# Taking the steps of an attention loop two at a time on TensorE

## The chip, the cores and the metric

The kernel runs on one core of a Trainium2 chip. A core has several engines that run their own programs side by side and meet through semaphores: TensorE (PE in the profile; PEld are its weight loads), VectorE (DVE), ScalarE (ACT), GpSimd (POOL), and SyncE (SP), which issues DMAs. The metric is the device time of one execution in microseconds (us), lower is better. Three timed runs of the kernel before took 3057.32 to 3058.01 us, median 3057.8.

## The reference

Eight images of 64 channels and 56 x 56 points (3136 tokens each) go through a convolution, an attention and a mixture of experts, each added to its input:

```python
x = x + _L0_conv_ref(_gn(x), L0_conv_weight)      # 3x3 convolution of the group-normed image
t = _to_tokens(x)
t = t + _L1_attn_ref(_ln_t(t), Wq, bq, Wk, bk, Wv, bv)   # one head of 64, softmax over 3136 keys
t = t + _L1_ffn_ref(_ln_t(t), gate_w, gate_b, w1, w2, w3) # 16 experts of 128, the best 2 per token
x = _from_tokens(t, x)
```

In the attention, `scores = q k / 8`, `attn = softmax(scores)`, `out = attn v`. In an expert, `hidden = silu(x w1) * (x w2)` and `out = hidden w3`.

## The kernel before

**Tiling.** An image's 3136 queries are cut into 7 chunks of 448 (`CHUNKS`, `CHUNK`), its keys into 25 tiles of 128 (`KEY_TILES`). The main loop goes over chunks; 8 images give 56 chunks of attention, and the same loop also runs the convolution of the next image ("pre"), what follows the attention for the chunk before ("post": residual, norm, gate, routing) and the experts of a chunk 11 places back. Chunk n is at position `c = n % 7` of its image. From n = 11 on the loop also carries experts: 5 pairs of expert tiles for a chunk, 2 pairs for an image's last one. After the 56 chunks a tail finishes the experts and the outputs without attention.

**Steps.** Each engine's `body` runs through the same 25 steps `i` of a chunk (L1401 on PE, L744 on ACT, L1077 on DVE), so the order on an engine is written out by hand; nothing is scheduled at run time.

- `scores(at, i)` (L1209) multiplies key tile i with the chunk's queries into one of two PSUM banks `ps_s`, in two passes (`q_a` at L1219, `q_b` at L1221). It waits until ACT's exponential (L749) has read the tile two back. ACT turns the scores into `prob`, of which there are 7 buffers.
- `maxima(n + 1, ...)` (L1181) works ahead for the next chunk: it multiplies a query tile of 112 with 448 keys into one of two banks `ps_m` (L1196), and DVE's `reduces` (L900, L903) takes the maximum of each row. Maximum m waits for the reduction of m - 2. There are 28 per chunk; the tables `MAXIMA` and `MAXIMA_ROUTING` (L73, L74; the second for c = 0) say how many belong to each step, and `max_reach` (L1490) adds them up. In a step, one maximum follows the score and the others follow `weigh`.
- `weigh` (L1224) multiplies four `prob` tiles with the values into `ps_o` (L1233), at steps 5, 9, 13, 17 and 21; the last five tiles of a chunk come at step 1 of the next.
- At step 23 `shift` (L1201) turns the maxima of the next chunk, which wait for DVE's `max_neg`, and ACT writes them into the queries' first row (L741); the next chunk's first score waits for that.

**Other work of a step.** `STEPS` (L57) lists it: on PE `conv` at 1, `tokens` at 3, `attended` at 4, `turned2` at 10, `gate` at 11, `turned` at 16; `queries` at 18 (17 for c = 0), `combined` at 2 and 21 in some chunks, the routing matmuls at 19 and 20 for c = 0. An expert pair g takes five steps (`EXPERT_STEPS`, L67): `fx` (PE transposes into bank `ps_z`, ACT evicts to `fxT`) at 3 + 4g, `hidden` (four passes into `ps_x`, weights addressed by a register; ACT takes a tanh) at 4 + 4g, `gated` (DVE, L1051 and L1055, writes `hid`) at 5 + 4g, `turn` (PE transposes `hid` into `ps_z`, ACT evicts to `hidT`, L721) at 6 + 4g, `down` (PE into `ps_x`, ACT evicts to `fy`, L727) at 7 + 4g. So at step 7 the `fx` of pair 1, which needs the bank of `turn`, stands ahead of the `down` of pair 0, which needs `hidT`. Both wait for ACT's eviction of the `turn` one step earlier. In the same way `gate` at 11 waits for the eviction of `turned2` at 10. `hidden` waits for the eviction of the last `down` (`bank_x`).

**DVE's order** in a step is: the reductions of this step's maxima, then the other work: the norms (`norm2a`, `norm2b`, `apply2` at 6, 7, 8, with a power on GpSimd in between, L621), `stats` at 9, `combine` (L1057) at 0 and 18 in some chunks, `gated`, and in chunks with c = 3 `route_experts` at 4, 5, 9, 13 and 17.

Of the kernel before, what the change touches and what calls it, by code (L numbers as in the profile page):

```python
# [78 lines left out]
KEY_TILES = -(-TOKENS // 128)  # L79
# [108 lines left out]
def expert_steps(at):  # L188

    if at.attends:  # L190
        return [(i, name, at, pair) for i, _, name, pair in EXPERT_STEPS
                if at.active("experts") and pair < at.pair_count()]
    steps, pairs = [], alone_pairs()
    here = [k for k, (mine, _) in enumerate(pairs) if mine.n == at.n]
    if here and here[-1] == len(pairs) - 1:
        here += [len(pairs) + k for k in range(3)]
    for place, k in enumerate(here):
        for name, behind in (("fx", 0), ("hidden", 1), ("gated", 1), ("down", 3), ("turn", 2)):
            if 0 <= k - behind < len(pairs):
                steps.append((1 + 4 * place, name) + pairs[k - behind])  # L200
    return steps
# [12 lines left out]
def build(nc, x, conv_w, wq, bq, wk, bk, wv, bv, gate_w, gate_b, w1, w2, w3, out):  # L214
# [11 lines left out]
    with ctx:  # L226
# [143 lines left out]
        def keys_of(p, c):  # L370

            k = key_tiles(p)
            if c < CHUNKS - 1:
                return [(0, CHUNK, k[:, c * PER:(c + 1) * PER, 0:TILE])]
            own = OWN * TILE
            return [(0, own, k[:, KEY_TILES - OWN:KEY_TILES, 0:TILE]), (own, CHUNK, k[:, 0:FILLED, TILE:128])]
# [800 lines left out]
        def _(pe):  # L1177
# [3 lines left out]
            def maxima(n, u, which):  # L1181

                for m in which:
                    if m == 0:
                        pe.wait_ge(s["qa_ready"], ONE + n + 1)
                    if m >= 2:

                        pe.wait_ge(s["max_red"], ONE + n * TILES + (m - 1))
                    kb, j = m // PER, m % PER
                    if m == 0 and n:  # L1190
                        pe.wait_ge(s["k_ready"], ONE + (u + 1) * CHUNKS - 1)
                    if m == TILES - PER or n == 0:

                        pe.wait_ge(s["k_ready"], ONE + u * CHUNKS + kb + 1)
                    for first, last, keys in keys_of(u % 2, kb):
                        done = t.matmul(ps_m[m % 2][0:TILE, first:last],  # L1196
                                        q_a[:, bass.ds(n % QUERIES, 1), j * TILE:(j + 1) * TILE].rearrange("p a c -> p (a c)"),
                                        keys, start=True, stop=True)
                    done.then_inc(s["max_done"], 1)
# [9 lines left out]
            def scores(at, i):  # L1209
                p = at.u % 2  # L1210
                if i == 0:
                    pe.wait_ge(s["shift_ready"], ONE + at.n + 1)
                    pe.wait_ge(s["q_ready"], ONE + at.n + 1)
                t_of = at.n * KEY_TILES + i
                if t_of >= 2:

                    pe.wait_ge(s["p_ready"], ONE + t_of - 1)
                keys, now = slice(i * 128, (i + 1) * 128), bass.ds(at.n % QUERIES, 1)
                t.matmul(ps_s[t_of % 2][:, 0:CHUNK], k_a[p][:, keys], q_a[:, now, :].rearrange("p a c -> p (a c)"),  # L1219
                         start=True, stop=False)  # L1220
                t.matmul(ps_s[t_of % 2][:, 0:CHUNK], k_a[p][:, keys], q_b[:, now, :].rearrange("p a c -> p (a c)"),  # L1221
                         start=False, stop=True).then_inc(s["s_done"], 1)

            def weigh(n, u, first):  # L1224

                if first == 0:

                    pe.wait_ge(s["z_ready"], ONE + n)
                    pe.wait_ge(s["given"], ONE + (u + 1) * (TILE // GIVEN) * 16)
                for i in range(first, KEY_TILES if first == LAST_GROUP else first + GROUP):  # L1230
                    pe.wait_ge(s["p_ready"], ONE + n * KEY_TILES + (i + 1))
                    side = 64 * (i % 2)
                    t.matmul(ps_o[side:side + CHANNELS, 0:CHUNK], v_s[u % 2][:, i, :], prob[(n * KEY_TILES + i) % PROBS][:],  # L1233
                             start=(i < 2), stop=(i >= KEY_TILES - 2)).then_inc(s["pv_done"], 1)
# [47 lines left out]
            def queries(n, u, c):  # L1282
                bank_y.take(("q_ready", n + 1))
                pe.wait_ge(s["k_ready"], ONE + n + 1)
                for first, last, keys in keys_of(u % 2, c):
                    t.matmul(ps_y[:, first:last], qk_hi[:], keys, start=True, stop=False)
                    done = t.matmul(ps_y[:, first:last], qk_lo[:], keys, start=False, stop=True)
                done.then_inc(s["q_done"], 1)
# [27 lines left out]
            def combined(k):  # L1316
                bank_y.take(("out_ready", k + 1))
                wait_apart(pe, s["c_ready"], ONE + k + 1)
                for j in range(PER):
                    last = t.transpose(ps_y[:, j * TILE:(j + 1) * TILE], t_out[:, j, :], ident[0:TILE, 0:TILE])  # L1320
                last.then_inc(s["c_t_done"], 1)
# [79 lines left out]
            def body(at):  # L1401

                pre, post = (at.index(n) for n in ("pre", "post"))
                if at.n <= ALL:
                    bank_x.readers = [("fy_ready", at.pairs_before())]
                    bank_z.readers = [("ht_ready", at.pairs_before()), ("xconv_ready", pre)]
                if at.n == ALL:
                    for bank in bank_h:
                        bank.readers = [("p_ready", ALL * KEY_TILES)]
                    for bank in (bank_turn, bank_down):  # L1410
                        bank.readers = [("max_red", ALL * TILES)]

                bank_y.readers = [] if at.attends and at.c else \
                    [("k_ready", pre), ("logit_used", post), ("out_ready", at.combined_before()),
                     ("rank_ready", min(max(at.u - (at.c == 0), 0), BATCHES)),
                     ("gn_var_ready", min(max(at.u + 2, 0), BATCHES))]
                routes = at.static and at.c == 0 and at.active("post")
                done = 0
                experts = expert_steps(at)
                for i in range(KEY_TILES):  # L1420
                    if at.attends:
                        scores(at, i)
                    reach = max_reach(at, i)
                    if at.ahead:
                        maxima(at.n + 1, at.next_u, range(done, min(done + 1, reach)))
                    first = i - 1 - GROUP
                    if i % GROUP == 1 and first >= 0 and at.attends:
                        weigh(at.n, at.u, first)
                    if i == 1 and at.active("post"):
                        weigh(at.index("post"), at.batch("post"), LAST_GROUP)  # L1430
                    if at.ahead:
                        maxima(at.n + 1, at.next_u, range(min(done + 1, reach), reach))
                        done = reach
                    if i == at.ask_at and at.asks:
                        queries(at.n + 2, *divmod(at.n + 2, CHUNKS))
                    for step, stage, name in STEPS:
                        if step == i and name in events and at.active(stage):
                            events[name](at)
                    for place, k in at.combines():
                        if i == COMBINED_AT[place]:  # L1440
                            combined(k)
                    for step, name, mine, pair in experts:
                        if step == i:
                            expert(mine, name, pair)
                    if i == SHIFT and at.ahead:
                        bank_y.take()
                        shift(at.n + 1)
                    if routes and i == 19:
                        route_total(at.batch("post"))
                    if routes and i == 20:  # L1450
                        route_rank(at.batch("post"))
# [33 lines left out]
            bank_y.take()  # L1485
            shift(0)
            iterations(body)


def max_reach(at, i):  # L1490

    return sum((MAXIMA if at.c else MAXIMA_ROUTING)[:i + 1])
# [21 lines left out]
```

## Time and profile before

| | before |
|---|---|
| timed runs, median of 3 | 3057.8 us |
| the profiled execution's own time | 3064.89 us |
| its span, first to last instruction | 3063.1 us |
| mean granted TensorE clock (of 2.4 GHz) | 0.949 |
| PE busy | 2610.8 us, 85% |
| DVE busy | 1922.5 us, 63% |
| ACT busy | 1318.7 us, 43% |
| POOL busy | 1013.3 us, 33% |

The page comes from one profiled execution. Instructions are named by line, engine and operation, with the tile written and the tiles read. "Idle before" is the time in which the engine stood still just ahead of an instruction, and behind the arrow stands what ended it. A matmul's length in the timeline is its latency; the next one starts before it ends, so what a matmul costs is read from the distance of two starts. ACT and DVE overlap a little in the same way. Times of the timelines are us from the span's start. The chunk most rows are taken from starts at 1606.39 and stands at position 4 of its image; a chunk of it has 25 scores, and a step is named by its score.

### The profile page before, as it was taken

Reading aid. Unit: us, or ns where it says so; the run is one execution under the profiler, and the core shown is the slowest. Engines: PE = TensorE matmul, PEld = TensorE weight load, DVE = VectorE, ACT = ScalarE, POOL = GpSimd, SP = SyncE. Lnnn points to the kernel's source line nnn. Section 1 sums busy time; section 2 is a strip of 40 time slices with the busy share of each in tenths; the row PEclk is TensorE's granted clock in tenths of the full one; section 3 lists DMA queues with packets and bytes.
Section 4 is the critical chain, followed back from the end, with each engine's and each line's share of the span. In section 5 each row is a group of like instructions: output and inputs, shape, how many; then the busy total and the mean of one; then the engine's idle time right before and its main releaser. Section 6 shows DMA issues by size and latency. Waiting matters only on the chain.

```text
span 3063.1 us, 46563 instructions
## 1 busy us (share of the span) xinstructions
PE 2610.8 (85%) x13913; PEld 1639.2 (54%) x13913; DVE 1922.5 (63%) x5340; ACT 1318.7 (43%) x2953; POOL 1013.3 (33%) x1089
## 2 busy tenths in 40 slices
PE   4799998999999999999999989999999989995460
PEld 2455555555556555555555555565556555554350
DVE  4576676766667676766676676767676666653231
ACT  1244443444445444444444544444444544452230
POOL 2022016000532245222532236222532245225556
PEclk8899999999999999999999999999999999997675
DMA  2133111111211122111211112121211111112232
GB/s 72 36 78 72 33 36 47 34 36 33 67 46 46 48 59 62 42 51 42 76 49 46 48 52 69 37 54 37 68 48 38 42 48 51 34 41 68 69 89 45
DMA packets 222524, 156.90 MB, mean 51 GB/s; under 512 B 98512, under 2 KB 212944, under 8 KB 222288
## 3 DMA queue, kind: packets, MB, share of 16 engines
q1 hardware_dynamic: 191120, 106.94, 13.0%
q0 software_dynamic: 31168, 46.98, 6.3%
q8 instruction: 128, 2.10, 0.3%
q14 instruction: 108, 0.88, 0.1%
HBM read 89.29 MB, written 63.83 MB: 50 GB/s over the span
## 4 chain that ended last, share of the span: by engine, by line
PE 50%; DVE 18%; issue 9%; POOL 8%; ACT 1%; DMA 1%; POOLq 0%; SPq 0%; DVEq 0%; ACTq 0%
PE ps_o L1233 13%; PE ps_m L1196 8%; PE ps_s L1219 6%; DVE max_part L903 5%; PE ps_s L1221 4%; POOL sorted_x L582 4%; PE ps_x L1377 4%; PE ps_z L1259 3%; PE ps_x L1392 3%; POOL got L603 2%; PE ps_z L1362 2%; PE ps_z L1385 2%; DVE hid L1055 2%; POOL ln_s L621 1%; DVE up L1051 1%
## 5 line engine op out<-in xcount | busy, mean ns | idle before, releaser
L903 DVE TENSOR_REDUCE max_part<-ps_m 112x1 f32<-112x448 f32 x1568 | 952.0, 620 | 688.6 <-PE ps_m L1196 673.8
L749 ACT ACTIVATE prob<-ps_s 128x448 f32<-128x448 f32 x1400 | 757.9, 543 | 923.5 <-PE ps_s L1221 910.5
L1196 PE MATMUL ps_m<-k_a,q_a 128*112 128x448 f32 (+2 forms) x1792 | 606.9, 370 | 46.2 <-DVE max_part L903 33.3
L1219 PE MATMUL ps_s<-q_a,k_a 128*128 128x448 f32 x1400 | 605.7, 433 | 27.0 <-ACT q_a L741 14.9
L1233 PE MATMUL ps_o<-prob,v_s 128*64 128x448 f32 x2800 | 624.4, 554 | 0.0
L603 POOL DMA_INDIRECT got<-sorted_y,slot x448 | 428.0, 955 | 371.9 <-DVE t_out L1069 205.4
L582 POOL DMA_INDIRECT sorted_x<-xn,slot x448 | 428.4, 956 | 269.4 <-issue 219.2
L1221 PE MATMUL ps_s<-q_b,k_a 128*128 128x448 f32 x1400 | 516.2, 369 | 0.0
L1196 PEld LDWEIGHTS ps_m<-k_a,q_a 128*112 128x112 f32 x1792 | 305.3, 177 | 237.7 <-DVE max_part L903 125.2
L1219 PEld LDWEIGHTS ps_s<-q_a,k_a 128*128 128x128 f32 x1400 | 267.2, 191 | 226.8 <-issue 177.7
L621 POOL TENSOR_TENSOR ln_s<-ln_s,minus_half 112x4 f32<-112x4 f32 x56 | 58.2, 1040 | 995.3 <-DVE ln_s L813 962.8
L1233 PEld LDWEIGHTS ps_o<-prob,v_s 128*64 128x64 f32 x2800 | 179.5, 137 | 282.1 <-issue 239.3
L1221 PEld LDWEIGHTS ps_s<-q_b,k_a 128*128 128x128 f32 x1400 | 269.3, 192 | 6.3 <-issue 2.6
L617 POOL TENSOR_TENSOR ln_s<-ln_s,minus_half 112x4 f32<-112x4 f32 x56 | 57.2, 1022 | 343.5 <-DVE ln_s L813 343.5
L1259 PE MATMUL ps_z<-xg,wT 128*64 128x224 f32 x1344 | 153.3, 381 | 17.2 <-ACT xg L669 17.1
L1377 PE MATMUL ps_x<-w_hi,fxT 128*128 x414 | 147.5, 364 | 10.4 <-issue 3.2
L1392 PE MATMUL ps_x<-w3s,hidT 128*128 x828 | 131.0, 282 | 25.8 <-issue 19.9
L1385 PE MATMUL ps_z<-ident,hid 128*128 128x128 f32 x414 | 84.7, 286 | 78.1 <-DVE hid L1055 78.1
L712 ACT ACTIVATE fxT<-ps_z 128x256 fp32r<-128x256 f32 x256 | 98.7, 386 | 121.0 <-PE ps_s L1377 85.9
L716 ACT ACTIVATE th<-ps_x 128x256 f32<-128x256 f32 x207 | 79.4, 384 | 151.7 <-PE ps_x L1377 151.5
L1320 PE MATMUL ps_y<-ident,t_out 112*128 112x112 f32 x224 | 37.0, 295 | 122.5 <-DVE t_out L1069 122.4
L1392 PEld LDWEIGHTS ps_x<-w3s,hidT 128*128 128x128 f32 x828 | 111.0, 194 | 53.0 <-issue 49.7
(182 smaller groups left out, 2995.2 us busy)
## 6 DMA issues: line engine op xcount, KB each, us to landing
fx<-sorted_x SPq DMA_DIRECT2D x48, 384.0 KB, 3.5
sorted_y<-fy SPq DMA_DIRECT2D x48, 320.0 KB
fx<-sorted_x SPq DMA_DIRECT2D x56, 256.0 KB, 2.8
xh<-in_x SPq DMA_DIRECT2D x96, 126.0 KB
x_st<-in_x SPq DMA_DIRECT2D x100, 112.0 KB, 2.6
sorted_x<-fy POOLq DMA_DIRECT2D x24, 320.0 KB, 5.8
sorted_x<-xn,slot POOLq DMA_INDIRECT x448
got<-sorted_y,slot POOLq DMA_INDIRECT x448
```

The lines of the kernel that those rows point to most:

```text
L582: g.indirect_dma_start(out=sorted_x[b % 2], out_offset=bass.IndirectOffsetOnAxis(ap=slot[:, b % 4, k, c * PER + j:c * PER + j + 1], axis=0 ...
L603: g.indirect_dma_start(out=got[k % 2][m][:, j, :], out_offset=None, in_=sorted_y[b % 2], in_offset=bass.IndirectOffsetOnAxis(ap=slot[:, b ...
L749: a.activation(prob[(at.n * KEY_TILES + i) % PROBS][:], ps_s[(at.n * KEY_TILES + i) % 2][:, 0:CHUNK], ACT.Exp).then_inc(s["p_ready"], 1)
L903: v.tensor_reduce(max_part[:, m % PER, m // PER:m // PER + 1], ps_m[m % 2][0:TILE, 0:CHUNK], AX.X, ALU.max).then_inc(s["max_red"], 1)
L1196: done = t.matmul(ps_m[m % 2][0:TILE, first:last], q_a[:, bass.ds(n % QUERIES, 1), j * TILE:(j + 1) * TILE].rearrange("p a c -> p (a c)"), ...
L1219: t.matmul(ps_s[t_of % 2][:, 0:CHUNK], k_a[p][:, keys], q_a[:, now, :].rearrange("p a c -> p (a c)"), start=True, stop=False)
L1221: t.matmul(ps_s[t_of % 2][:, 0:CHUNK], k_a[p][:, keys], q_b[:, now, :].rearrange("p a c -> p (a c)"), start=False, stop=True).then_inc(s[" ...
L1233: t.matmul(ps_o[side:side + CHANNELS, 0:CHUNK], v_s[u % 2][:, i, :], prob[(n * KEY_TILES + i) % PROBS][:], start=(i < 2), stop=(i >= KEY_T ...
L1259: last = t.matmul(ps_z[64 * half:64 * half + 64, 0:CHUNK // 2], wT[:, down, k, :], xg[:, top:top + ROWS // 2, k:k + SIDE], start=(down == ...
L1377: last = t.matmul((ps_x if at.attends else ps_s[f % 2])[:, j * 2 * HIDDEN:(j + 1) * 2 * HIDDEN], fxT[:, j * SLOTS:(j + 1) * SLOTS], w12[pa ...
L1385: last = t.transpose((ps_z if at.attends else ps_m[0])[:, j * SLOTS:(j + 1) * SLOTS], hid[:, j, :], ident[:])
L1392: last = t.matmul((ps_x if at.attends else ps_m[1])[:, j * CHANNELS:(j + 1) * CHANNELS], hidT[:, j * SLOTS:(j + 1) * SLOTS], w3s[:, bass.d ...
```

## The change

Only PE's loop over the steps changes. At an even step, the scores of this step and the next are issued one behind the other, four passes, then up to two maxima. Then follows the even step's other work, then the odd step's. What is left of the maxima of an odd step stands behind its `weigh`, as before. Step 24 stays alone. The tables, the waits inside the functions and the programs of the other engines are the same. After the attention's chunks the loop runs as before.

```diff
                 for i in range(KEY_TILES):
-                    if at.attends:
-                        scores(at, i)
-                    reach = max_reach(at, i)
-                    if at.ahead:
-                        maxima(at.n + 1, at.next_u, range(done, min(done + 1, reach)))
+                    if at.attends and i % 2 == 0:
+                        for tile in range(i, min(i + 2, KEY_TILES)):
+                            scores(at, tile)
+                        if at.ahead:
+                            reach = min(done + 2, max_reach(at, i + 1))
+                            maxima(at.n + 1, at.next_u, range(done, reach))
+                            done = reach
+                    reach = max(done, max_reach(at, i))
                     first = i - 1 - GROUP
                     if i % GROUP == 1 and first >= 0 and at.attends:
                         weigh(at.n, at.u, first)
                     if i == 1 and at.active("post"):
                         weigh(at.index("post"), at.batch("post"), LAST_GROUP)
                     if at.ahead:
-                        maxima(at.n + 1, at.next_u, range(min(done + 1, reach), reach))
+                        maxima(at.n + 1, at.next_u, range(done, reach))
                         done = reach
```

## Rows read from the trace of the kernel before

**Rows 1.** PE's waits over the whole span: us in total, times, longest.
```profile
PE ps_z L1385 <- DVE hid L1055: 78.1, 99, 1.2
PE ps_m L1196 <- DVE max_part L903: 33.3, 58, 2.2
```

**Rows 2.** Timeline of PE, one chunk, steps 2 and 3: start, length, instruction.
```profile
1613.03 0.47 PE L1219 MATMUL ps_s<-q_a,k_a 128*128 128x448 f32 x1
1613.34 0.36 PE L1221 MATMUL ps_s<-q_b,k_a 128*128 128x448 f32 x1
1613.54 0.56 PE L1196 MATMUL ps_m<-k_a,q_a 128*112 128x448 f32 x2
1613.94 0.37 PE L1219 MATMUL ps_s<-q_a,k_a 128*128 128x448 f32 x1
...
1614.62 0.99 PE L1196 MATMUL ps_m<-k_a,q_a 128*112 128x448 f32 x2
```

**Rows 3.** Timeline of PE, same chunk: score 6, `turn` at step 10, score 12.
```profile
1620.87 0.47 PE L1219 MATMUL ps_s<-q_a,k_a 128*128 128x448 f32 x1
...
1629.45 0.44 PE L1385 MATMUL ps_z<-ident,hid 128*128 128x128 f32 x2 [0.84 <-DVE hid L1055]
...
1631.66 0.45 PE L1219 MATMUL ps_s<-q_a,k_a 128*128 128x448 f32 x1
```

**Rows 4.** Timeline of DVE: step 6's reduction and the operation before `turn`.
```profile
1621.78 0.62 DVE L903 TENSOR_REDUCE max_part<-ps_m 112x1 f32<-112x448 f32 x1 [1.05 <-PE ps_m L1196]
...
1628.97 0.42 DVE L1055 TENSOR_TENSOR hid<-up,ps_x 128x256 f32<-128x256 f32 x1
```

**Rows 5.** Timeline of ACT: eviction of `down` at step 11, eviction of `turn` at step 22.
```profile
1631.89 0.28 ACT L727 ACTIVATE fy<-ps_x 128x128 f32<-128x128 f32 x1
...
1652.50 0.38 ACT L721 ACTIVATE hidT<-ps_z 128x256 f32<-128x256 f32 x1 [0.98 <-PE ps_z L1385]
```

**Rows 6.** Timeline of PE: scores of steps 18 and 22, then `turn` and `down`.
```profile
1642.94 0.47 PE L1219 MATMUL ps_s<-q_a,k_a 128*128 128x448 f32 x1
...
1650.36 0.36 PE L1219 MATMUL ps_s<-q_a,k_a 128*128 128x448 f32 x1
...
1652.03 0.44 PE L1385 MATMUL ps_z<-ident,hid 128*128 128x128 f32 x2 [1.09 <-DVE hid L1055]
...
1653.02 0.65 PE L1392 MATMUL ps_x<-w3s,hidT 128*128 x4 [0.16 <-ACT hidT L721]
```

**Rows 7.** Timeline of PE, the same chunk, step 4: `hidden`, first and last pass.
```profile
1617.95 0.36 PE L1377 MATMUL ps_x<-w_hi,fxT 128*128 x1
...
1618.39 0.28 PE L1377 MATMUL ps_x<-w_lo,fxT 128*128 x1
```

**Rows 8.** Timeline of PE, step 12: `hidden`, first and last pass.
```profile
1632.61 0.38 PE L1377 MATMUL ps_x<-w_hi,fxT 128*128 x1
...
1633.43 0.28 PE L1377 MATMUL ps_x<-w_lo,fxT 128*128 x1
```

**Rows 9.** Timeline of PE, steps 14 and 15: `turn`, then the next `fx`.
```profile
1636.62 0.38 PE L1385 MATMUL ps_z<-ident,hid 128*128 128x128 f32 x2
...
1637.54 0.41 PE L1362 MATMUL ps_z<-ident,fx 128*128 128x128 f32 x2
```

**Rows 10.** Timeline of PE, another chunk, step 20, behind a combine on DVE.
```profile
1851.94 1.04 PE L1196 MATMUL ps_m<-k_a,q_a 128*112 128x112 f32 x4 [0.29 <-DVE max_part L903]
```

**Rows 11.** Timeline of PE, a chunk without expert work: a maximum, `turned2`.
```profile
331.11 0.46 PE L1196 MATMUL ps_m<-k_a,q_a 128*112 128x448 f32 x1 [0.65 <-DVE max_part L903]
...
334.62 0.58 PE L1305 MATMUL ps_y<-ident,xn 112*128 112x112 f32 x4 [0.60 <-DVE xn L947]
```

**Rows 12.** Timeline of PE, a chunk at position 1: `turned2` and `turn` of step 10.
```profile
1830.59 0.57 PE L1305 MATMUL ps_y<-ident,xn 112*128 112x112 f32 x4 [1.20 <-DVE xn L947]
...
1832.34 0.44 PE L1385 MATMUL ps_z<-ident,hid 128*128 128x128 f32 x2 [1.18 <-DVE hid L1055]
```

**Rows 13.** Busy time of PE, PEld, DVE, ACT, POOL, then PEclk, in one stretch.
```profile
1834.00:1841.00 7.00, 7.00 (x27) 4.74 (x27) 4.02 (x13) 2.13 (x5) 4.29 (x5) 0.55 0.31 98
```

## The prediction

> **What bounds the kernel now.** I read the engine line of the page first, then the waits of TensorE (PE), then the timelines of PE, VectorE (DVE) and ScalarE (ACT) through one chunk. PE is busy 85% of the span and, in the attention's 56 chunks, hardly idle: its instructions stand shoulder to shoulder in program order. Its only waits that recur there are short ones for DVE: `turn` waits for `hid` 99 times, 78.1 us in all, and the maxima wait for a reduction 58 times, 33.3 us [rows 1]. So a chunk's time is the sum of PE's passes plus the waits that the order of its program leaves uncovered. The change adds and removes no instruction at all; it only exchanges neighbours on PE. What it is worth is therefore found pair by pair, in one question: which wait did the moved score passes and maximum cover, and which do they cover now?
>
> **The unit costs.** A score's two passes take 0.51 us behind transposes or `weigh` (0.31 and 0.20), and 0.41 behind another score or maximum; a maximum takes 0.20 [rows 2]. In steps 4 to 18 a pair of steps becomes 0.92 us of passes, 0.40 of maxima, then all else. Each pair that had other fp32 work between its scores saves 0.10 on the second one, counted below.
>
> **The change, pair by pair, for a chunk at position 4 of an image.** S6 means the score of step 6, and so on.
>
> Steps 0 and 1, 4 and 5, 16 and 17, 24: the same instructions in an order that no wait notices: nothing. (A chunk's second score comes one maximum, 0.20 us, sooner; if the exponential that frees its bank were later than that, those 0.20 would show once a chunk.)
>
> Steps 2 and 3 have four maxima. The third waits for the first one's reduction: it starts at 1614.62, 1.08 behind the first at 1613.54, although S3 and two maxima fill only 0.81 of that [rows 2]. S3 now stands ahead of the first maximum, so the whole chain starts 0.41 later and PE waits for it with nothing to do: +0.4. Bounds 0 and 0.5.
>
> Steps 6 to 11. From step 6's reduction (1621.78) to `turn` of step 10 (1629.45) runs a path of 7.67 us through DVE, the norm and `hid`, and PE waits 0.84 at its end [rows 3, 4]. The first maximum of the pair now follows two scores, so the path begins 0.41 later. Behind `turn` 2.21 us pass before S12 [rows 3], of which S11 and a maximum, now done earlier, took 0.71. What replaces them is the round through ACT. Its price stands at step 22: `turn` starts at 1652.03, its eviction at 1652.50 for 0.38, and the next user of the result at 1653.02: 0.99 [rows 5, 6]. The gate fits inside it, so S12 comes about 1.6 behind `turn`. Together 0.41 - 0.61: -0.2. The same round at steps 6 and 7 costs PE about 0.7, but there the DVE path sets the end, so it is paid for by the wait at step 10.
>
> Steps 12 and 13. `hidden` starts 0.95 behind S12 (1631.66 to 1632.61), where a score and a maximum need 0.71, and its four passes start over 0.82, against 0.44 at step 4 [rows 3, 7, 8]. The bank it needs was evicted only at 1632.17 [rows 5], and passes that are issued just in time come with gaps. Two more passes and one more maximum now lie between, 0.61 us: issue is ahead again, as at step 4. 0.24 + 0.38: -0.6. Bounds: 0, if the gaps belong to the addresses read from registers and not to the late release; -0.7 with the 0.1 of the light pass. I take -0.6, since step 4 has the same instruction without gaps.
>
> Steps 14 and 15. `turn` is at 1636.62 and the next `fx` at 1637.54, 0.92 later, with S15 and a maximum in between [rows 9]. Now nothing lies between: 0.99 of waiting, with the 0.61 of work moved ahead: +0.7. DVE's `hid` is long ready here. Bounds 0.5 and 0.8.
>
> Steps 18 to 21, 7.42 us now (1642.94 to 1650.36) [rows 6]: the same loss at `turn` of 18, of which one maximum takes 0.1 back, and the same gain at `hidden` of 20, about half as large: +0.25.
>
> Steps 22 and 23. `turn` comes 1.67 behind S22 and has waited 1.09 for `hid` [rows 6]. Before the change one of the last two maxima stood ahead of `weigh`, now both stand behind it, so DVE has a second reduction (0.62 [rows 4], less if the two overlap; I take 0.5) between `weigh` and `hid`; the moved maximum itself makes S22 0.2 later. `turn` at S22 + 1.97, then the round of 0.99 as now: +0.3. Bounds 0 and 0.4.
>
> Sum for this chunk: 0.4 - 0.2 - 0.6 + 0.7 + 0.25 + 0.3 = +0.85 us.
>
> **The other chunks**, estimates by the same steps. Positions 2 and 5 combine on DVE at step 18, and the maxima at 20 wait for it before [rows 10] and after: +0.5 each. Position 6: +0.2. Position 1 waits on GpSimd for its norm anyway: -0.15. In position 0 the routing table leaves a maximum behind `weigh`, `turn` waits for `hid` at steps 6, 10 and 14 already, and the ACT round is paid out of that: -0.2. In position 3 DVE works through the expert codes without a gap, so PE's order costs nothing until step 18, and then the last maxima queue less: -0.7. Seven chunks: +1.0; the 45 chunks with expert work are 6.4 such images: +6 us. The ten chunks with attention's other work but no experts: steps 2 and 3 +0.4; steps 6 to 11 are DVE's, with waits of 0.65 and 0.60 [rows 11], and the second maximum of step 10's pair now stands ahead of `turned2` and behind the norm on DVE: +1.3; steps 18 to 21 lose a queue of maxima: -1.0. +0.7 each, +7 us. The lead-in and the tail after the last chunk are not touched.
>
> Sum: +13 us. The profiled execution took 3064.9 us (span 3063.1), 7.1 above the median of the timed runs, 3057.8. 3064.9 + 13 = 3077.9; carried to the median, 3071 us, +0.4%. It is a small remainder of large terms: some 70 us lost at `turn` and at steps 2 and 3, and nearly as much gained.
>
> **The rivals.**
> A, much slower: the gaps of `hidden` stay. Speaks for it that S4 to S5 and a block of eight small passes preceded the good case at step 4; against it the release time. Then 0.6 and 0.3 in 38 chunks with those steps are not won back: +35 us, 3106 us.
> B, faster: DVE gets ahead. With two maxima per pair, each odd step's reduction lies ready before its step, where DVE now stands idle for it (1.05 us ahead of step 6's [rows 4]), so `hid` is ready sooner and the waits at `turn` go. The place is steps 10 and 22. It decides once `hid` ends before the pair's four passes and two maxima do, 1.3 us behind the first score. Against it: at step 10 the path runs through the norm, not through reductions, and at 22 the last reductions come later. If half of the 78.1 goes [rows 1], 3071 - 39 = 3032 us; if a quarter, 3051.
> C, clock. Waits now fall together, at `turn` and right behind it. In one chunk at position 1, soon after waits of 1.20 and 1.18 us close together, the granted clock was 0.55 for 7 us of busy passes [rows 12, 13]: mostly the lower of its two levels, 1.2 GHz, so some 3 us lost. Once more in each of 45 chunks: +140 us, 3211 us. Against it: the wait of 1.09 at step 22 is followed by no fall. The Trainium skill, page "TensorE: Matmul & The Clock Gate", section "HAM oscillation — how this bites in real kernels", says that idle gaps between groups of matmuls can throttle the clock again and again. The trace agrees as far as that one stretch goes [rows 13].
> D, nothing: DVE's own order is untouched, and if DVE set the pace of whole chunks the time would stay at 3058 us. Against it: DVE is busy 63%.
>
> **How the numbers follow.** Forecast 0.50, with its own range 3045 to 3092; A 0.16; B 0.25; C 0.03; D 0.06. About 0.2%, 6 us, is what a measurement here can tell from no change. Faster: 0.23 of B and 0.04 of the forecast, 0.27. Same: D 0.06, 0.13 of the forecast, 0.02 of B, 0.21. Slower: the rest, 0.52. The range reaches down to B's half and up past A: 3034 to 3112; beyond it lie C and the outer parts of A and B.
>
> **What would show it.** In the profile after: `fx` and `down` waiting for ACT's `hidT` about 0.55 us, some 150 times, where now this wait hardly appears; `hidden` with passes 0.11 to 0.2 apart at step 12; the third maximum of steps 2 and 3 waiting for DVE in every chunk; waits for `hid` at 10 and 22 still there. If the waits for `hid` are gone, B holds; if `hidden` keeps its gaps, A; a granted clock under 0.94 over the span speaks for C.

## The result and the profile after

| | before | after |
|---|---|---|
| timed runs, median | 3058.6 us (8 runs) | 3122.0 us (8 runs, 3113.3 to 3131.5) |
| ratio, 95% interval | | 1.0202 (1.0186 to 1.0219) |
| profiled execution, its span | 3064.9 us, 3063.1 us | 3118.9 us, 3117.2 us |
| mean granted TensorE clock | 0.949 | 0.944 |
| first to last attention score on PE | 2639.6 us | 2695.7 us |

The kernel became 2% slower. The direction was forecast, the size was not: +63 us instead of +13, and 3122 lies above the range's upper end of 3112. The last line of the table, from the first and the last score in the two timelines, places the whole difference of the two profiled executions, +56 us, in the 56 chunks of the main loop; the lead-in is 2.2 us shorter, the tail as before.

The page of after gives the busy time by engine and, in 40 slices, the granted clock. PE does the same work in the same number of instructions; the slices of the main loop say 9 but for the first ones, which say 8 (the last five are the tail).

```profile
PE 2603.2 (84%) x13913; PEld 1692.3 (54%) x13913; DVE 1912.1 (61%) x5340; ACT 1274.3 (41%) x2953; POOL 1011.8 (32%) x1089
...
PEclk8899999999999999999999999999999999997675
```

PE's waits in after (us in total, times, longest), to be held against [rows 1]:

```profile
PE ps_m L1196 <- DVE max_part L903: 82.7, 104, 3.6
PE ps_z L1385 <- DVE hid L1055: 44.6, 86, 1.0
PE ps_z L1362 <- ACT hidT L721: 37.0, 83, 0.6
...
PE ps_x L1392 <- ACT hidT L721: 21.9, 39, 0.6
PE ps_z L1362 <- issue: 20.3, 39, 0.5
...
PE ps_y L1205 <- DVE max_neg L910: 8.5, 17, 1.6
```

The waits for `hid` went from 78.1 to 44.6 us, the maxima's waits for reductions rose from 33.3 to 82.7, and the forecast waits behind `turn` are there: 83 + 39 + 39 = 161 of them, of 0.49 us on average.

The same chunk as in [rows 2 to 9] starts at 1645.77 in after. PE's timeline (start, length, instruction, idle before) at steps 2, 6, 10, 12, 14, 15 and 22:

```profile
1653.33 0.57 PE L1196 MATMUL ps_m<-k_a,q_a 128*112 128x448 f32 x2
1654.42 0.99 PE L1196 MATMUL ps_m<-k_a,q_a 128*112 128x448 f32 x2 [0.52 <-DVE max_part L903]
...
1660.65 0.47 PE L1219 MATMUL ps_s<-q_a,k_a 128*128 128x448 f32 x1
...
1669.64 0.44 PE L1385 MATMUL ps_z<-ident,hid 128*128 128x128 f32 x2 [0.46 <-DVE hid L1055]
...
1671.48 0.45 PE L1219 MATMUL ps_s<-q_a,k_a 128*128 128x448 f32 x1
...
1672.79 0.28 PE L1377 MATMUL ps_x<-w_hi,fxT 128*128 x1
...
1673.13 0.28 PE L1377 MATMUL ps_x<-w_lo,fxT 128*128 x1
...
1676.32 0.38 PE L1385 MATMUL ps_z<-ident,hid 128*128 128x128 f32 x2
1677.22 0.41 PE L1362 MATMUL ps_z<-ident,fx 128*128 128x128 f32 x2 [0.52 <-issue]
...
1690.22 0.36 PE L1219 MATMUL ps_s<-q_a,k_a 128*128 128x448 f32 x1
...
1692.16 0.44 PE L1385 MATMUL ps_z<-ident,hid 128*128 128x128 f32 x2 [0.96 <-DVE hid L1055]
1693.16 0.65 PE L1392 MATMUL ps_x<-w3s,hidT 128*128 x4 [0.56 <-ACT hidT L721]
```

Each forecast event stands here. The third maximum starts 1.09 behind the first, as in [rows 2], but now with 0.52 of idle time in between. `hidden` of step 12 spreads its four passes over 0.34 (1672.79 to 1673.13) instead of 0.82 [rows 8]. `fx` stands 0.90 behind `turn` with nothing in between [rows 9]. `turn` of step 22 comes 1.94 behind its score, where 1.97 was forecast, and `down` a round of 1.00 later.

Averages over all chunks of a position, from the starts of the scores in both timelines, tell which terms held. Position 4:

| steps | forecast | measured, us |
|---|---|---|
| 2, 3 | +0.4 | +0.41 |
| 6 to 11 | -0.2 | +0.09 |
| 12, 13 | -0.6 | -0.63 |
| 14, 15 | +0.7 | +0.56 |
| 16, 17 | 0 | -0.13 |
| 18 to 21 | +0.25 | +0.28 |
| 22, 23 | +0.3 | +0.36 |
| 0, 1, 4, 5, 24 | 0 | +0.03 |
| sum | +0.85 | +0.97 |

So most of the exchange was read rightly where it was read step by step. The missing 43 us are in three places that this chunk doesn't show.

**Steps 0 and 1 at the lower clock.** In chunks 11 to 48 these steps take 6.64 us outside position 0, before and after. In 12 of these chunks in after, all at positions 2, 3, 5 or 6, they take 7.3 to 8.2. One of them starts at 1547.73. PE's timeline from the step 22 ahead of it:

```profile
1545.01 0.44 PE L1385 MATMUL ps_z<-ident,hid 128*128 128x128 f32 x2 [0.57 <-DVE hid L1055]
1546.01 0.65 PE L1392 MATMUL ps_x<-w3s,hidT 128*128 x4 [0.56 <-ACT hidT L721]
...
1547.73 0.64 PE L1219 MATMUL ps_s<-q_a,k_a 128*128 128x448 f32 x1 [0.26 <-ACT q_a L741]
1548.17 0.57 PE L1221 MATMUL ps_s<-q_b,k_a 128*128 128x448 f32 x1
1548.54 0.57 PE L1219 MATMUL ps_s<-q_a,k_a 128*128 128x448 f32 x1
```

Three waits stand in less than 4 us. Behind them a score pass is 0.57 long and 0.37 from the next, where 0.36 and 0.20 are usual. The busy times by stretch (PE, PEld, DVE, ACT, POOL, then the granted clock) give 0.53 for the 3 us from 1547.7: nearly all of it the lower level, 1.2 GHz instead of 2.4. In before the same steps of this chunk run at full clock; the last line below is theirs, from before.

```profile
1544.00:1547.70 3.70, 2.34 (x15) 1.36 (x13) 1.01 (x4) 2.28 (x7) 2.85 (x3) 1.00 0.32 78
1547.70:1550.70 3.00, 2.97 (x8) 1.97 (x10) 0.80 (x2) 2.07 (x4) 2.25 (x3) 0.53 0.85 203
...
1512.80:1515.80 3.00, 3.00 (x15) 1.68 (x16) 1.24 (x2) 2.03 (x4) 2.39 (x3) 1.00 0.89 217
```

**Chunks without experts** lost 2.3 us each instead of 0.7, the first eleven 24.9 together. PE's timeline of one of them in after, steps 10, 16, 18 and 22:

```profile
527.42 0.46 PE L1196 MATMUL ps_m<-k_a,q_a 128*112 128x448 f32 x1 [0.72 <-DVE max_part L903]
...
536.46 0.46 PE L1196 MATMUL ps_m<-k_a,q_a 128*112 128x448 f32 x1 [1.02 <-DVE max_part L903]
...
539.81 0.57 PE L1196 MATMUL ps_m<-k_a,q_a 128*112 128x448 f32 x2
...
540.89 0.46 PE L1196 MATMUL ps_m<-k_a,q_a 128*112 128x448 f32 x1
...
546.60 0.60 PE L1205 MATMUL ps_y<-ident,max_neg 112*128 112x112 f32 x4 [0.40 <-DVE max_neg L910]
```

And DVE's timeline beside the second of these waits: the reduction that the maximum at 536.46 waits for starts at 535.79, behind the operation of the norm that ends `apply1`.

```profile
535.45 0.42 DVE L890 TENSOR_TENSOR xn<-v_s,xn 112x252 fp32r<-112x252 f32 x1
535.79 0.62 DVE L903 TENSOR_REDUCE max_part<-ps_m 112x1 f32<-112x448 f32 x1
```

**Position 3** was forecast at -0.7 and measured at +0.96; +0.52 of it is the first place again.

### The profile page after: what moved, and what is told of

The parts are those of the page before. It is cut to its first block, busy times and chain, and to the rows that moved or that the text cites. A ratio compares the mean times of both kernels' runs of the same rounds, so it can differ in the third digit from the quotient of the medians.

```text
span 3117.2 us, 46563 instructions
## 1 busy us (share of the span) xinstructions
PE 2603.2 (84%) x13913; PEld 1692.3 (54%) x13913; DVE 1912.1 (61%) x5340; ACT 1274.3 (41%) x2953; POOL 1011.8 (32%) x1089
## 4 chain that ended last, share of the span: by engine, by line
PE 53%; DVE 16%; issue 8%; POOL 6%; ACT 2%; DMA 1%; POOLq 0%; SPq 0%; DVEq 0%; ACTq 0%
PE ps_o L1233 13%; PE ps_m L1196 7%; PE ps_s L1219 7%; DVE max_part L903 6%; PE ps_s L1221 5%; PE ps_z L1259 3%; PE ps_x L1392 3%; PE ps_x L1377 3%; POOL sorted_x L582 3%; PE ps_z L1362 2%; POOL got L603 2%; PE ps_z L1385 2%; DVE hid L1055 1%; POOL ln_s L621 1%; PE ps_y L1312 1%
## 5 line engine op out<-in xcount | busy, mean ns | idle before, releaser
L749 ACT ACTIVATE prob<-ps_s 128x448 f32<-128x448 f32 x1400 | 746.7, 541 | 834.1 <-PE ps_s L1221 833.5
L1233 PE MATMUL ps_o<-prob,v_s 128*64 128x448 f32 x2800 | 630.8, 559 | 0.0
L1196 PE MATMUL ps_m<-k_a,q_a 128*112 128x448 f32 (+2 forms) x1792 | 542.4, 376 | 90.8 <-DVE max_part L903 82.7
L1219 PE MATMUL ps_s<-q_a,k_a 128*128 128x448 f32 x1400 | 588.7, 420 | 27.8 <-ACT q_a L741 14.2
L1362 PE MATMUL ps_z<-ident,fx 128*128 128x128 f32 x512 | 109.6, 298 | 84.5 <-ACT hidT L721 37.0
L721 ACT ACTIVATE hidT<-ps_z 128x256 f32<-128x256 f32 x207 | 79.2, 383 | 129.7 <-PE ps_z L1385 129.4
```

Source lines behind the costliest of these rows:

```text
L749: a.activation(prob[(at.n * KEY_TILES + i) % PROBS][:], ps_s[(at.n * KEY_TILES + i) % 2][:, 0:CHUNK], ACT.Exp).then_inc(s["p_ready"], 1)
L1196: done = t.matmul(ps_m[m % 2][0:TILE, first:last], q_a[:, bass.ds(n % QUERIES, 1), j * TILE:(j + 1) * TILE].rearrange("p a c -> p (a c)"), ...
L1362: last = t.transpose(ps_z[:, j * SLOTS:(j + 1) * SLOTS], fx[:, 2 * pair + j, :, :].rearrange("p a b -> p (a b)"), ident[:])
```

## The experiments

Times are medians of the timed runs, ratios stand against before, timed beside each kernel. Before itself took 3058.6 us beside the change, 3062.8 beside `e1` to `e4` and 3061.3 beside `e5` to `e8`, so a difference of some 4 us between two of these kernels says nothing. Where steps are compared, the starts of the scores in the two timelines are meant, averaged over the chunks of a position.

**Is it the round through ACT?** In `e1_turn_odd` the expert pairs begin one step later, so that a whole step's work again stands between `turn` and `fx`.

```diff
-    (3 + 4 * g + at, order, name, g) for g in range(PAIRS) for at, order, name in
+    (4 + 4 * g + at, order, name, g) for g in range(PAIRS) for at, order, name in
```

> The kernel after, with all five steps of an expert pair one step later (fx at 4 + 4g instead of 3 + 4g). `turn` then stands at an odd step, and the next even step's four score passes and two maxima lie between it and the fx and down that wait for ACT's eviction of it; `fx` and `hidden` share a block, but `weigh` lies between them. Theory of the uncovered round: the waits of fx and down for hidT (37.0 and 21.9 us after) nearly vanish, steps 6-7, 14-15 and 18-19 no longer cost 0.6 each, and with the longer waits gone the clock falls less often; 40 to 70 us less than the change, 3050 to 3080. Rival, the second maximum of a pair stands behind DVE and that is what costs: its wait of 82.7 us stays, and the time stays within 15 us of the change.

Measured: 3334.1 us, ratio 1.0871 (1.0841 to 1.0901). The expectation was wrong. Its first half came true: the list of PE's waits has no `fx` and no `down` behind `hidT` among its first twelve. But now `turn` stands one score pair behind `hidden`, and making `hid` takes longer than that. The waits of PE, and the place in the timeline (step 8 of the chunk of [rows 2]):

```profile
PE ps_z L1385 <- DVE hid L1055: 293.3, 200, 3.7
```

```profile
1775.43 0.28 PE L1377 MATMUL ps_x<-w_lo,fxT 128*128 x1
...
1776.35 0.56 PE L1196 MATMUL ps_m<-k_a,q_a 128*112 128x448 f32 x2
1779.33 0.44 PE L1385 MATMUL ps_z<-ident,hid 128*128 128x128 f32 x2 [2.41 <-DVE hid L1055]
```

From the last pass of `hidden` to `turn` 3.9 us pass (1775.43 to 1779.33), in which ACT and DVE make `hid`, and PE has 1.5 us of work for them (3.9 less the 2.41 in which it stands still). A pair of steps has two places; whichever of the two producers gets none stands on PE. This run also spent 423 us of the main loop at the lower clock, against 58 in before and 103 in after (worked out chunk by chunk from the granted clock: the length by twice what is missing to 1). 423 - 103 is 320 us more at half speed, up to 160 of the 212 us that it is slower than the change, if PE was busy in all of it. So it tells what waits do to the clock more than what the round costs.

**How much do the first eleven chunks cost?** `e2_single_early` takes steps in twos from chunk 11 on only, and in the order of before until then.

```diff
-                    if at.attends and i % 2 == 0:
-                        for tile in range(i, min(i + 2, KEY_TILES)):
+                    twos = tuple(range(0, KEY_TILES, 2)) if at.n >= 11 else ()
+                    if at.attends and (i in twos or i - 1 not in twos):
+                        many = 2 if i in twos else 1
+                        for tile in range(i, min(i + many, KEY_TILES)):
...
```

> The kernel after, but the first 11 chunks, which carry no experts, keep the order of before (one score, one maximum a step). Theory: these chunks lost some 25 us in the profile (2.3 us each), so 20 to 28 us less than the change, 3094 to 3102; and from the twelfth chunk on every step takes as long as after. Rival, what they lose is clock that falls anywhere: the total stays within 8 us of the change.

Measured: 3098.5 us, ratio 1.0103 (1.0076 to 1.0131), 23.5 us below the changed kernel, against 24.9 us that these chunks lost by the scores' starts. Two fifths of the loss belong to 11 of the 56 chunks. The expectation that the other 45 take as long as in after did not hold: in its profiled execution, the slowest of four, they are 10.3 us longer, 6.1 of it at steps 0 and 1. There 16 chunks start at the lower clock, all at the same four positions, but nine of them are other chunks than in after.

**Is it the clock?** `e3_fill` puts four more score passes ahead of score 23, in chunks with experts, into the bank that this score then overwrites: 0.80 us of work for nothing, in the place where PE waits for `hid`.

```diff
                         for tile in range(i, min(i + 2, KEY_TILES)):
+                            if tile == 23 and at.active("experts"):
+                                t_of, now = at.n * KEY_TILES + tile, bass.ds(at.n % QUERIES, 1)
+                                pe.wait_ge(s["p_ready"], ONE + t_of - 1)
+                                for _ in range(4):
+                                    t.matmul(ps_s[t_of % 2][:, 0:CHUNK], k_a[at.u % 2][:, 23 * 128:24 * 128],
+                                             q_a[:, now, :].rearrange("p a c -> p (a c)"), start=True, stop=True)
                             scores(at, tile)
```

> The kernel after, with four more score passes (0.8 us, their output overwritten by the real ones) ahead of the score of step 23 in chunks with experts, where TensorE then waits for DVE's hid (0.6 to 0.9 us) and for ACT's hidT (0.56). Theory that the clock falls at the start of a chunk because these waits follow one another: the falls at steps 0 and 1 go (steps 0 and 1 back to 6.64 us from up to 8.2), and although 45 times 0.8 us of work is added, the time is 5 to 25 us less than the change. Rival, the length of steps 0 and 1 is no matter of the waits at 22 and 23: 5 to 15 us more than the change, and steps 0 and 1 still reach 8.2.

Measured: 3100.6 us, ratio 1.0117 (1.0100 to 1.0134): 21.4 us faster than the change, with more work. PE's timeline over the same chunk border as above, and the granted clock behind it:

```profile
1537.80 0.97 PE L1427 MATMUL ps_s<-q_a,k_a 128*128 128x448 f32 x4
...
1539.02 0.38 PE L1385 MATMUL ps_z<-ident,hid 128*128 128x128 f32 x2
1539.95 0.65 PE L1392 MATMUL ps_x<-w3s,hidT 128*128 x4 [0.56 <-ACT hidT L721]
...
1541.68 0.47 PE L1219 MATMUL ps_s<-q_a,k_a 128*128 128x448 f32 x1 [0.26 <-ACT q_a L741]
1541.98 0.37 PE L1221 MATMUL ps_s<-q_b,k_a 128*128 128x448 f32 x1
```

```profile
1541.70:1544.70 3.00, 3.00 (x15) 1.55 (x16) 1.15 (x2) 2.02 (x4) 2.38 (x3) 1.00 0.86 205
```

`turn` no longer waits, the two waits behind it are as they were, and the clock stays at 1.00. Of the 12 long starts of a chunk none is left. By the starts of the scores, steps 0 and 1 of the 45 chunks are 17.0 us shorter in all than in after. Steps 22 and 23, where the passes were put, are 2.5 us longer in all, and no other pair of steps differs by more than 1.6. So the covered wait itself brought nothing; what was won is the clock of the steps behind it. The main loop is 13.8 us shorter by the two profiled executions, of which this kernel's is the slowest of four.

**Do the two add up?** `e6_single_fill` is both edits together.

> The kernel after with both edits that gained alone: the order of before in the first 11 chunks, and four more score passes ahead of the score of step 23 in the chunks with experts. Alone they took 24 and 21 us from the change. Theory that they are two separate parts: both together, 3072 to 3084, so that the exchange itself costs 10 to 22 us against before, near the forecast of 6 for these chunks. Rival, both only removed the same clock falls: 3090 to 3100.

Measured: 3077.5 us, ratio 1.0057 (1.0041 to 1.0074). Alone the two took 23.5 and 21.4 us from the change, together 44.5. Counted against before, timed beside each, it is 27.7 and 25.6 alone and 47.2 together, so they add up within 6 us; the near equality of 44.9 and 44.5 is luck, since the four times of `e2_single_early` alone spread over 18 us. What is left, 16 us, is the exchange in chunks with experts, but not it alone: in these 45 chunks the lower clock now holds for 16 us, against 45 in before (over the whole loop 25 against 58), so up to 15 us of clock are won at the same time, at position 1 above all (1.95 us shorter). These chunks together are 8.5 us longer than in before, so the exchange by itself costs between 8 and 23 us; in after the 45 chunks without their steps 0 and 1 lost 15.2.

**Which twos cost?** `e7_three_twos` is before with twos at steps 2, 14 and 18 alone, from chunk 11 on: the three places where the working had only losses.

```diff
-                    if at.attends:
-                        scores(at, i)
-                    reach = max_reach(at, i)
-                    if at.ahead:
-                        maxima(at.n + 1, at.next_u, range(done, min(done + 1, reach)))
+                    twos = (2, 14, 18) if at.n >= 11 else ()
+                    if at.attends and (i in twos or i - 1 not in twos):
+                        many = 2 if i in twos else 1
...
```

> The order of before with twos only at steps 2, 14 and 18 of the chunks with experts, where the change lost. Theory: steps 2-3 cost 0.41 more in 45 chunks, 14-15 some 0.55 in 32 and 18-19 some 0.6 in 38, 18 + 18 + 23 = 59 us, so 3110 to 3130, about as slow as the whole change with its 13 twos. Rival, the losses only move waits that come anyway: 3060 to 3085.

Measured: 3119.2 us, ratio 1.0184 (1.0167 to 1.0201). The steps give about +0.4, +0.57 and +0.60 at positions 2, 4 and 5, and the others there at most 0.2. These three account for 57.0 of the 58.7 us that the 45 chunks grew by in the profiled execution. That three of twelve twos cost about as much as the whole change doesn't mean that the other nine cancel: in after the same three places cost 55.3 us of these chunks and steps 0 and 1, by the clock, 16.0, while all other steps together gave 40.1 back. PE's waits show two of the three losses as they were described, at the maxima (33.3 before) and between `turn` and `fx` (no such line before):

```profile
PE ps_m L1196 <- DVE max_part L903: 41.6, 65, 2.2
...
PE ps_z L1362 <- issue: 20.5, 40, 0.5
```

**Do the gaps of `hidden` belong to its addresses or to the late release?** `e8_free_work` is before with the maximum of step 12 run four times over, in chunks with experts: 0.61 us more work between S12 and `hidden`.

```diff
-                        maxima(at.n + 1, at.next_u, range(done, min(done + 1, reach)))
+                        maxima(at.n + 1, at.next_u, range(done, min(done + 1, reach)),
+                               4 if i == 12 and at.active("experts") else 1)
```

> The kernel before, with the first maximum of step 12 in chunks with experts run four times into the same bank: three more passes (0.61 us) between `down` of step 11 and `hidden` of step 12. Theory that the gaps of `hidden` come from issue that is not ahead when the bank is released: with 0.61 us more to do the four passes close up to 0.12 apart, steps 12-13 keep their length of 4.1 to 4.2 us, and 45 times 0.61 us of work costs 0 to 8 us (it has nothing to close in the image's last expert chunk). Rival, the gaps belong to the addresses from registers: steps 12-13 grow by 0.6, and the time by 22 to 28 us.

PE's timeline at step 12 (this kernel's lines are one higher, so L1378 is `hidden`):

```profile
1634.52 0.97 PE L1197 MATMUL ps_m<-k_a,q_a 128*112 128x448 f32 x4
1635.33 0.28 PE L1378 MATMUL ps_x<-w_hi,fxT 128*128 x1
...
1635.68 0.28 PE L1378 MATMUL ps_x<-w_lo,fxT 128*128 x1
1635.80 0.37 PE L1220 MATMUL ps_s<-q_a,k_a 128*128 128x448 f32 x1
```

The four passes take 0.35 instead of 0.82 [rows 8], and S13 starts 1.77 behind S12 (1634.03), where it was 1.89 (1631.66 to 1633.55): 0.61 us of work in its way, and it comes no later. Rival A's mechanism falls with this. On average steps 12 and 13 changed by +0.06, -0.02 and +0.02 at positions 2, 4 and 5. The whole kernel, though, took 3073.4 us, ratio 1.0037 (1.0023 to 1.0051), 12 us more, where 0 to 8 were expected: the added work isn't free at position 1, whose steps 10 to 13 have a wait for GpSimd's norm and time at the lower clock: +1.2 a chunk, 7 us in all, as much as the whole main loop grew by in the profiled execution (6.9). At positions 3 and 6 steps 12 and 13 grow too (+0.40 and +0.30), but steps 16 and 17 give it back (-0.38 and -0.43). The remaining 5 us of the medians I can't place.

**Twos only where they gain.** `e4_select` takes twos at 4, 8, 10, 12, 16 and 20, from chunk 11 on.

```diff
+                    twos = (4, 8, 10, 12, 16, 20) if at.n >= 11 else ()
...
```

> Twos only where a `hidden` or `turned2` gains by them: pairs at steps 4, 8, 10, 12, 16 and 20 of the chunks with experts, the order of before everywhere else. Theory (the change is a sum of gains at these pairs and losses at steps 2, 6, 14, 18 and 22): steps 12-13 keep 3.52, 16-17 3.87, 20-21 0.3 to 0.5 less than before, steps 2-3, 6-7, 14-15, 18-19 and 22-23 are those of before; 40 to 70 us less than the kernel before, 2990 to 3020. Rival, the gains exist only because the pairs before them lost time, so that issue ran ahead: within 10 us of the kernel before.

Measured: 3021.7 us, ratio 0.9859 (0.9841 to 0.9877), just above the expected upper end. Steps 12 and 13 give -0.58, 8 and 9 -0.28, 16 and 17 -0.15, 20 and 21 -0.31 to -0.43. Steps 22 and 23 still lose 0.28, since both last maxima stand behind `weigh`. The gains are there without the losing twos ahead of them, so the rival of the expectation falls. The clock falls here too: of the eleven chunks behind a `turn` that waited 1.36 or 1.37, six have part of their steps 0 and 1 at the lower clock, though `down` waits 0.16 at most; of those behind a wait of 0.98 or less, none. One of the six, with the granted clock from its first score at 1293.65 on:

```profile
1290.90 0.44 PE L1385 MATMUL ps_z<-ident,hid 128*128 128x128 f32 x2 [1.37 <-DVE hid L1055]
...
1291.90 0.69 PE L1392 MATMUL ps_x<-w3s,hidT 128*128 x4 [0.16 <-ACT hidT L721]
...
1293.60:1296.60 3.00, 3.00 (x9) 1.99 (x10) 0.62 (x1) 2.21 (x5) 0.00 (x0) 0.55 0.70 152
```

`e5_best` puts the first maximum that is left over at an odd step ahead of `weigh` again, drops the two at 4, and takes 20 alone in the early chunks.

```diff
+                    twos = (8, 10, 12, 16, 20) if at.n >= 11 else (20,)
...
+                    if at.ahead and i - 1 in twos:
+                        maxima(at.n + 1, at.next_u, range(done, min(done + 1, reach)))
+                        done = min(done + 1, reach)
```

> Twos at steps 8, 10, 12, 16 and 20 of the chunks with experts and at step 20 alone of the first 11 chunks; in the odd step of such a two, the first maximum that is left is issued ahead of `weigh` and not behind it. Theory: the kernel with twos at 4, 8, 10, 12, 16, 20 lost 0.28 us at steps 22-23 because both last maxima stood behind `weigh`; with one of them ahead again, steps 22-23 are back to those of before and 8 to 15 us are won on it, plus some 3 us in the first chunks: 3000 to 3015. Rival, the loss at 22 belongs to the two at 20 itself: within 4 us of 3022.

Measured: 3005.5 us, ratio 0.9812 (0.9795 to 0.9828), within what was expected, and the fastest of the kernels here. Steps 22 and 23 are back at their time before except at position 0 (+0.41); against `e4_select` they win 11.2 us in the profiled executions, and steps 0 and 1, where one chunk instead of six is left at the lower clock, 4.7. The two at 20 in the first eleven chunks brought nothing (+0.7 us, where some -3 were expected). PE's timeline of the chunk of [rows 6] shows why: one maximum at 1620.11 ahead of `weigh`, one behind, and `turn` 1.66 behind S22 (1.67 before).

```profile
1620.11 0.51 PE L1196 MATMUL ps_m<-k_a,q_a 128*112 128x112 f32 x2
1620.55 1.72 PE L1233 MATMUL ps_o<-prob,v_s 128*64 128x448 f32 x8
1622.20 0.51 PE L1196 MATMUL ps_m<-k_a,q_a 128*112 128x112 f32 x2
1622.55 0.36 PE L1219 MATMUL ps_s<-q_a,k_a 128*128 128x448 f32 x1
...
1624.21 0.44 PE L1385 MATMUL ps_z<-ident,hid 128*128 128x128 f32 x2 [1.09 <-DVE hid L1055]
```

## Why the prediction was right, and where it went wrong

Three steps of the prediction failed, in its own terms: the clock stood at nothing in the sum and cost some 16 us at steps 0 and 1; the chunks without experts were put at +0.7 each and lost 2.3; and at position 3 "PE's order costs nothing until step 18" did not hold.

**Right.** What bounds the kernel: no operation changed, and the difference is one of waits. The terms at steps 2 and 3, 12 and 13, 14 and 15, 18 to 21 and 22 and 23 are each within 0.15 us of the measured mean at position 4. Steps 6 to 11 were 0.3 too good, and the path of DVE was not the cause: `turn` of step 10 comes 8.99 behind S6 (1660.65 to 1669.64) instead of 8.58 [rows 3], later by the 0.41 that was forecast, so the round of steps 6 and 7 (+0.59) is made up by then, as the working said; the wait itself shrank from 0.84 to 0.46. But S12 comes 1.84 behind `turn` (1671.48), where 1.6 was forecast. Apart from steps 0 and 1, positions 2, 5 and 6 measured +0.61, +0.57 and +0.24, forecast +0.5, +0.5 and +0.2. Of the signs that were named, the waits behind `turn` (161 for "some 150"), the closed ranks of `hidden`, the third maximum's wait and the waits for `hid` at 10 and 22 are all there. B's ground, that `hid` comes sooner, is not seen here: `turn` of step 10 comes 0.41 later and that of step 22 0.27 later behind the scores, though each waits less. Of the 78.1 us 33.5 did go, and were paid again at `fx`, `down` and the maxima. That PE's only recurring waits were short ones for DVE was read too narrowly: each chunk's first score also waited for ACT's `q_a` (56 times, 14.9 us), the third of the three waits ahead of the falls.

**Wrong: rival C, the clock, as all or nothing.** It was priced at 3 us in each of 45 chunks and given 0.03, because the wait of 1.09 at step 22 is followed by no fall [rows 6]. That argument overlooked that the change adds to this wait: `down` waited 0.16 there and waits 0.56 now. A second wait isn't needed for it, though: in `e4_select` a `turn` that waited 1.37 had the same fall behind it. The clock fell in part: 12 chunks of 45, 0.6 to 1.6 us each, 16 us by the scores' starts (a 13th, 1.2 us, at position 0). Over the whole main loop the lower clock held for 103 us, in 27 chunks, against 58 us in 12. The test that was named, a granted clock under 0.94 over the span, was too coarse for it: 0.944. `e3_fill` and `e6_single_fill` show the cause as far as it goes: covering one of the waits removes every one of these falls, and took 21 us from the change. The Trainium skill, page "TensorE: Matmul & The Clock Gate", section "A second HAM failure mode: psum-queue depth-cycling", tells of a kernel whose TensorE pauses briefly and often between groups of matmuls while it goes round its PSUM banks, and whose clock swings between its levels for that. These traces agree in part: gaps of 0.57, 0.56 and 0.26 us in 3.3 us stand ahead of a fall, but behind gaps like these the clock fell in 12 of 45 chunks only, and they are waits for DVE and ACT.

**Wrong: the chunks without experts.** Forecast +0.7 each in ten chunks, measured +1.8 without the clock and 24.9 us in all in eleven. By steps: 2 and 3 +0.41 (+0.4 forecast), 4 and 5 -0.27 (none forecast), 6 to 11 +1.1 (+1.3), 16 and 17 +0.56 (none), 18 to 21 -0.3 (-1.0), 22 and 23 +0.28 (none). Three steps of the working failed here. That steps 16 and 17 are "the same instructions in an order that no wait notices" overlooked that the second maximum of the pair now stands ahead of `turned`, and so waits for a reduction that DVE holds back behind `apply1`, the very mechanism that the working had at step 10. Of the gain of 1.0 at steps 18 to 21 0.7 is missing: steps 18 and 19 cost 0.3, by what the working had at steps 2 and 3, a third maximum 1.08 behind the first (539.81 to 540.89), and not here; steps 20 and 21 gave 0.6, and why no more stays open. And steps 22 and 23, put at nothing, cost 0.3, since `shift` now waits 0.40 for the last reductions, as `turn` does in chunks with experts. The rest, some 4 us beside the first chunk's 3, goes with the lower clock: 13.5 us of it in these eleven chunks before, 31.7 after.

**Wrong: position 3.** "DVE works through the expert codes without a gap, so PE's order costs nothing until step 18": steps 2 and 3 (+0.43) and 6 and 7 (+0.59) were paid there too, steps 10 and 11 gave 0.56 back, and 12 to 17 cost 0.41 more; the gain at steps 18 to 21 came (-0.87), and steps 22 and 23 took 0.27 of it back. Without steps 0 and 1 it is +0.44 instead of -0.7. Since `e6_single_fill`, with little time at the lower clock, has +0.72 there, it is the order and not the clock. Position 1 gained 0.67 where 0.15 were forecast; its fall [rows 13] comes less often now: of six such chunks in five before (22, 29, 36, 43 and 50), in four after (15, 22, 36 and 50).

The sum, by the profiled executions: forecast +13; chunks without experts 24.9 instead of 7, +18; steps 0 and 1, +17; position 3, 1.1 in 6.4 images, +7. That makes +55 of the +56 measured. As a margin: single executions of after lie between 3113 and 3132 us, and those with a lower granted clock (0.940 against 0.946) are the longer ones.

**Open.** Why these chunks and not others. All 12 follow a chunk whose step 22 holds `turn`; none is at position 4, whose predecessor has no `turn` there, nor at position 1, where `turn` waits 0.32 only. But in the image of chunks 35 to 41 the same three waits, 0.56, 0.56 and 0.26, are followed by no fall at all, and in the image before it by four. In `e2_single_early`, with the same order in these chunks, it is 16 chunks, three of them in the image of chunks 35 to 41. So it isn't the chunk that decides; what does, between two equal stretches, isn't seen in these rows.

## What to carry to other kernels

When an order by hand is regrouped, the same instructions are regrouped for every kind of pass through the loop, so each kind wants its own sum: the eleven chunks with the least work cost most per chunk here. A producer and its consumer that were a step apart can become neighbours; count for each pair of steps which engine's answer no longer has a place to come in. And regroup one pair at a time: five of the twelve twos, with one maximum put back ahead of `weigh`, made the kernel 1.9% faster, three others alone made it 1.8% slower.

## What the runs showed of the hardware that was not expected

The clock can fall behind waits of about half a microsecond, where several come close together: 0.57, 0.56 and 0.26 us in 3.3 us were followed by 3 us at a granted clock of 0.53, though only in 12 of 45 chunks. 0.80 us of useless passes in 45 chunks, 36 us of work, made the changed kernel 21 us faster. And work put ahead of an instruction that starts late behind its bank's release can cost nothing at all in its place: with 0.61 us more in front of it, `hidden` ran its passes 0.12 apart instead of 0.2 to 0.4, and the score behind it came 0.12 us sooner.
